# First unit's projections, squares and token split moved ahead in a Trainium2 kernel

## The chip, the cores and the metric
The kernel runs on all eight NeuronCores of one Trainium2 chip. Each core has TensorE (PE, matrix products into PSUM), VectorE (DVE), ScalarE (ACT), GpSimd (POOL) and SyncE (SP, which issues DMAs here). Each engine works through its own instructions in order and waits on semaphores that others raise. The cores share no work: core 2b takes one part of sequence b and core 2b+1 the other, 384 tokens each. The metric is the device time in microseconds of the slowest core, median of the runs.

## The reference
Four sequences of 512 tokens, 128 channels. First a sparse attention (here "attention A") with 16 query and 4 key heads, over the last 23 keys and every 23rd key before, then a layernorm. Then six layers, each an attention in windows of 32 tokens and a feed-forward part, then a last layernorm.

```python
x = _layernorm(x + attn_A(x, Wq, Wk, Wv, Wo))
y = x
for i in range(6):                         # DEPTH
    t = shift_tokens(y)                    # half of the channels come from the token before
    q, k, v = split(t @ Wqkv[i])           # 16 heads of 64
    q, k = l2norm(q) * qs, l2norm(k) * ksc
    q = q * cos * scale + rotate_half(q) * sin * scale
    k = k * cos / scale + rotate_half(k) * sin / scale
    y = local_attention(q, k, v) @ Wo[i] + y   # window of 32, looks one window back
    a, gate = split(layernorm(shift_tokens(y)) * g + b @ W1[i] + b1)
    y = a * gelu(gate) @ W2[i] + b2 + y
out = _layernorm(x + y)
```

## The kernel before
Everything of a core stays in SBUF. Channels lie on the partitions, tokens along the free axis. The 384 tokens form three chunks of 128 (`CHUNKS`) and twelve blocks of 32 (`BLOCKS_A`).

**Attention A** goes block by block (`w`). For each, TensorE turns the probabilities (`turn_a`), ScalarE copies them from PSUM into `paT` (`keep_turned`), and VectorE or GpSimd computes their low half (`lower_turned`: a 32-bit word is held as two bf16 parts, the low part being the word less its high part). VectorE has blocks 2, 5, 8 and 11, GpSimd the others; where VectorE has the block, GpSimd splits two projection weights of layer 0 instead (`lower_weights`). Then TensorE multiplies with the values (`mix_a(w)`, two blocks behind `turn_a`). After four blocks a chunk is complete, and its output projection, residual and layernorm follow, spread over later turns of the loops: `heads_a`, `out_project_a`, `residual_a`, `ln_centre_a` (centring product), `ln_square_a`, `ln_var_a` (variance product), `ln_rstd_a`, `first_x` (writes the chunk of `x`). `first_norm(t, since, stage)` puts a stage of chunk s into turn `t = 4*(s+1) + 2 + since`. ScalarE then shifts the tokens into `xs` (`first_tokens`), and GpSimd splits them (`lower_x`); chunk 0 is ready to be projected then.

**The layers** are a software pipeline of units. A unit n is a chunk and four of the sixteen heads; there are 12 units in a layer and 72 in all. Each engine runs `for step in STEPS` from -6 on and calls its stages in an order written out by hand; `unit(step, lead, stage)` works on unit `step + lead`. For a unit: TensorE projects queries and keys (`project(n, 0)` and `project(n, 1)`, 6 products each), ScalarE squares both (`squared`), GpSimd takes the squares' low halves (`lower_squares`), TensorE sums them; VectorE multiplies with sines and cosines (`products`); SyncE exchanges neighbouring partitions of the sine part by two DMAs (`cross`, into `crossed`), GpSimd adds (`add`, into `rsum`). Norms, scores, softmax, the product with the values (`mix`) and, chunk by chunk, the feed-forward part come in later steps.

The first unit's projections are in step -3, and the norm stages of chunks 1 and 2 that are left over stand in steps -3 to 4 (`norm_a(tick(step))`). On TensorE `fill` and `keep_clock` issue products with zeros (`filler`), whose results nothing reads, where the engine would stand idle.

Lines of the profile: L1060 and L1313 split turned weights of attention A on VectorE and GpSimd, L1258 splits projection weights, L1297 splits tokens, L520 is `mix_a`, L455 filler, L540 `ln_centre_a`, L544 `ln_var_a`, L599 `project`, L887 `squared`, L1120 `products`, L1082 `first_x`, L423 `cross`, L1273 `add`, L1265 `lower_squares`.

Of the kernel before, what the change touches and what calls it, by code (L numbers as in the profile page):

```python
# [41 lines left out]
BLOCKS_A = SLOTS // Q_A  # L42
# [78 lines left out]
def build(nc, ins, out):  # L121
    with ExitStack() as ctx:
# [328 lines left out]
        def _(pe):  # L451
# [99 lines left out]
            for w in range(BLOCKS_A):  # L551
# [3 lines left out]
                turn_a(w)  # L555
                if w >= LAG_A:
                    mix_a(w - LAG_A)
            for w in range(BLOCKS_A - LAG_A, BLOCKS_A):
                mix_a(w)


# [14 lines left out]
                    keep_clock(B_NORM, 1)  # L576

            banked = [0, 0, 0]

            def bank_read(c):  # L580

# [7 lines left out]

            def project(n, c):  # L590

                l, s, qd = place(n)
                weights_ready(n)
                bank_read(c)
                banked[c] += 1
                u = unused(l, s)
                for j in range(2):
                    for i, (a, b) in enumerate(PARTS):
                        last = pe.matmul(PS[:, B_PROJ + c, j * P + u:(j + 1) * P],  # L599
                                         part(w_qkv[:, l % 2, 2 * qd + j, c * P:(c + 1) * P], a), part(xs[:, tokens(s)], b)[:, u:],  # L600
                                         start=(i == 0), stop=(i == 2))
                last.then_inc(proj[c], 1)
# [156 lines left out]
            def z_variance(s):  # L759
                pe.wait_ge(z_sq, s + 1)  # L760
                pe.matmul(PS[:, Z_BANKS[s], P:2 * P], mean_w[:, :], lnt_a[:, 0, tokens(s)], start=True, stop=True).then_inc(z_var, 1)

            for step in STEPS:
                fill(step)
                first_last_norm(step, 1, z_variance)
                unit(step, -3, mix, 0)
                early_chunk(step, 4, up, 1, f_xn, f_gates)
                unit(step, 0, scores)
                chunk(step, 3, ln_centre)
                fill(step)  # L770
                unit(step, -3, mix, 1)
                unit(step, 1, spread_norms)
                early_chunk(step, 4, up, 0, f_gate, f_up)
                first_last_norm(step, 0, z_centre)
                chunk(step, 1, out_project, 0)
                norm_a(tick(step))
                chunk(step, 3, ln_var)
                unit(step, 1, values)
                chunk(step, 2, out_project, 2)
                fill(step)  # L780
                unit(step, 3, project, 1)
                unit(step, 2, sum_squares)
                chunk(step, 2, out_project, 3)
                chunk(step, 1, out_project, 1)
                early_chunk(step, 4, down)
                unit(step, 3, project, 0)
                fill(step)
# [14 lines left out]
        def _(act):  # L802
# [75 lines left out]
            keep_turned(BLOCKS_A - 1)  # L878


            def squared(n, c):
                act.wait_ge(proj[c], n + 1)
                if n >= R3:
                    act.wait_ge(sumsq, n - R3 + 1)
                l, s, qd = place(n)
                u = unused(l, s)
                act.activation(pairs_of(sq[:, n % R3, c, :])[:, :, u:], pairs_of(PS[:, B_PROJ + c, 0:COLS])[:, :, u:],  # L887
                               ACT.Square).then_inc(squares[c], 1)
# [86 lines left out]
            def z_rstds(s):  # L975
# [2 lines left out]
                act.wait_ge(z_ln, s + 1)  # L978
                act.activation(lnt_a[:, 2, tokens(s)], lnt_a[:, 1, tokens(s)], ACT.Exp, scale=-0.5).then_inc(z_rstd, 1)

            for step in STEPS:
                chunk(step, 5, next_tokens)
                early_chunk(step, 4, table, GELU)
                early_chunk(step, 4, gates)
                early_chunk(step, 4, table, LN_EXP)
                first_last_norm(step, 1, z_square)
                unit(step, -1, exponents)
                chunk(step, 3, ln_square)
                norm_a(tick(step))
                unit(step, -3, keep_heads)  # L990
                chunk(step, 3, ln_log)
                unit(step, 1, copy_values)
                chunk(step, 3, ln_rstd)
                unit(step, 3, squared, 1)
                next_rotary(step + 1, 4)
                first_last_norm(step, 2, z_rstds)
                unit(step, 2, log_norms)
                unit(step, 3, squared, 0)
                unit(step, 2, norms)
# [251 lines left out]
        @block.gpsimd  # L1251
        def _(pool):
            def lower_weights(i):

                l, hp = i // PAIRS, i % PAIRS
                pool.wait_ge(w_loaded[hp], 16 * (l + 1))
                words = w_qkv[:, l % 2, hp, :]
                pool.tensor_tensor(part(words, LOW), words, part(words, HIGH), ALU.subtract).then_inc(w_split, 1)  # L1258

            def lower_squares(n, c):  # L1260
                pool.wait_ge(squares[c], n + 1)
                l, s, qd = place(n)
                u = unused(l, s)
                words = sq[:, n % R3, c, :]
                pool.tensor_tensor(pairs_of(sq_lo[:, n % R3, c, :])[:, :, u:], pairs_of(words)[:, :, u:],  # L1265
                                   pairs_of(part(words, HIGH))[:, :, u:], ALU.subtract).then_inc(squares_lo[c], 1)

            def add(n, c):
                pool.wait_ge(cosined[c], n + 1)
                pool.wait_ge(lanes_crossed[n % R4], 32 * (n // R4 + 1))  # L1270
                l, s, qd = place(n)
                u = unused(l, s)
                pool.tensor_tensor(pairs_of(rsum[:, n % R4, c, :])[:, :, u:], pairs_of(rsum[:, n % R4, c, :])[:, :, u:],  # L1273
                                   pairs_of(crossed[:, n % R4, c, :])[:, :, u:], ALU.add).then_inc(rotsum[c], 1)

            def lower_norms(n):
                pool.wait_ge(rnorm, n + 1)
                if n >= R4:
                    pool.wait_ge(spread_norm, n - R4 + 1)
                pool.tensor_tensor(rn_lo[:, n % R4, :], rn[:, n % R4, 4:8], part(rn[:, n % R4, 4:8], HIGH), ALU.subtract).then_inc(rn_parts, 1)  # L1280

            def lower_values(n):
                pool.wait_ge(v_raw, n + 1)
                words = v_own[:, n % V_RING, :]
                pool.tensor_tensor(part(words, LOW), words, part(words, HIGH), ALU.subtract).then_inc(v_parts, 1)  # L1285

            def next_weights(step, first):

                l, hp = step // LAYER_UNITS + 1, step % LAYER_UNITS - first
                if 1 <= l < DEPTH and 0 <= hp < PAIRS:  # L1290
                    lower_weights(l * PAIRS + hp)

            def lower_x(m):

                pool.wait_ge(xs_spread, m + 1)
                words = xs[:, tokens(m) if m < CHUNKS else rest(m % CHUNKS)]
                pool.tensor_tensor(part(words, LOW), words, part(words, HIGH), ALU.subtract).then_inc(xs_ready, 1)  # L1297

            def next_tokens(m):
                if m < (DEPTH - 1) * CHUNKS:  # L1300
                    lower_x(m + CHUNKS)

            def z_add(m):
                s = m % CHUNKS
                if m >= (DEPTH - 1) * CHUNKS:
                    pool.wait_ge(f_res, m + 1)
                    pool.wait_ge(a_kept, CHUNKS)
                    pool.tensor_tensor(z_sums[:, tokens(s)], xm[:, 1:][:, tokens(s)], x1[:, tokens(s)], ALU.add).then_inc(z_base, 1)

            def lower_turned(w):  # L1310
                pool.wait_ge(a_p, w + 1)
                words = paT[0:KEYS_A, w % TURNED_A, :]
                pool.tensor_tensor(part(words, LOW), words, part(words, HIGH), ALU.subtract).then_inc(a_p_parts[1], 1)  # L1313

            for w in range(BLOCKS_A):
                if splitter(w) == 1:
                    lower_turned(w)
                else:
                    lower_weights(2 * (w // 3))
                    lower_weights(2 * (w // 3) + 1)  # L1320
            for step in STEPS:
                unit(step, 2, lower_squares, 0)
                chunk(step, 5, next_tokens)
                unit(step, 0, lower_values)
                unit(step, 1, add, 0)
                next_weights(step - 2, 1)
                chunk(step, 3, z_add)
                unit(step, 3, lower_squares, 1)
                first_norm(tick(step), 6, lower_x)
                unit(step, 2, lower_norms)  # L1330
                unit(step, 2, add, 1)
# [63 lines left out]
```

## Time and profile before

| | |
|---|---|
| median of 3 runs | 426.95 us (426.37 to 430.14) |
| profiled execution | 418.71 us |
| its span (first to last instruction of the slowest core, core 6) | 416.9 us |
| spans of the eight cores | 412.7 to 416.9 us |
| busy share of that span | PE 92%, DVE 86%, ACT 78%, POOL 70% |
| chain that ended last, by engine | PE 59%, ACT 24%, issue 6%, DVE 4% |
| granted TensorE clock, mean of core 6 | 0.984 |

The profile is of one execution, on the slowest core; other cores can be asked for. A row of a timeline gives start, duration, engine, line, operation and tiles, and in brackets how long the engine stood idle before and which instruction ended that. The chain that ended last is followed back from the last instruction: at each step to what released it, or to the instruction before it on its engine. TensorE's busy time counts fillers too, so it does not say how much of it is needed.

### The profile page before, as it was taken

How to read it: one execution, taken by the hardware profiler on the slowest of the kernel's cores; microseconds unless marked ns; L12 is line 12 of the kernel's file. 1: busy time of each engine (PE TensorE's matmuls, PEld its weight loads, DVE VectorE, ACT ScalarE, POOL GpSimd, SP SyncE). 2: the span in 40 equal slices, each digit the busy share in tenths (PEclk: the TensorE clock that was granted, in tenths of full speed). 3: DMA queues.
4: the chain of work that ended last, by engine and by line, in shares of the span. 5: the costliest groups of instructions: out<-in, count | busy, mean ns of one | idle time of the engine just before them, and what ended most of it. 6: DMA issues, size and time to landing. Idle time of an engine off the chain costs nothing.

```text
span 416.9 us, 23259 instructions; the slowest of 8 cores (412.7 to 416.9 us)
## 1 busy us (share of the span) xinstructions
PE 383.0 (92%) x8769; PEld 314.0 (75%) x8785; DVE 358.3 (86%) x1151; ACT 325.5 (78%) x1278; POOL 290.2 (70%) x513
## 2 busy tenths in 40 slices
PE   7877889999999999999999999999899899999896
PEld 3665656888788787878787888878787778787674
DVE  5875599999999998999998999999899889999713
ACT  3574487788889989798879898898989697978525
POOL 0475879878678886689785878967797857686200
PEclk9998999999999999999999999999999999999969
DMA  7800254544543444434344534444433433232000
GB/s 198 265 2 27 84 141 132 135 115 132 147 129 108 129 139 133 142 106 140 112 141 119 142 106 148 124 123 141 132 120 119 130 105 100 67 103 76 22 2 19
DMA packets 36108, 47.46 MB, mean 114 GB/s; under 512 B 6688, under 2 KB 24992, under 8 KB 36000
## 3 DMA queue, kind: packets, MB, share of 16 engines
q1 hardware_dynamic: 35424, 45.64, 36.8%
q8 instruction: 72, 1.18, 1.4%
q14 instruction: 36, 0.29, 0.3%
q10 hardware_dynamic: 576, 0.35, 0.3%
HBM read 18.24 MB, written 0.20 MB: 44 GB/s over the span
## 4 chain that ended last, share of the span: by engine, by line
PE 59%; ACT 24%; issue 6%; DVE 4%; DMA 2%; SPq 2%; POOL 1%; ACTq 0%; DVEq 0%; POOLq 0%
PE PS L699 12%; ACT L958 10%; PE PS L719 10%; PE PS L599 10%; ACT pe L912 5%; PE PS L668 5%; PE PS L612 4%; PE PS L642 4%; ACT gate L954 3%; PE PS L661 3%; PE PS L455 2%; DMA crossed<-rsin 2%; PE PS L729 2%; PE PS L735 2%; PE PS L627 1%
## 5 line engine op out<-in xcount | busy, mean ns | idle before, releaser
L1265 POOL TENSOR_TENSOR sq_lo<-sq 128x256 bf16<-128x256 f32 (+1 forms) x144 | 88.2, 613 | 51.1 <-ACT sq L887 51.1
L1273 POOL TENSOR_TENSOR rsum<-rsum,crossed 128x256 f32<-128x256 f32 (+1 forms) x144 | 99.8, 693 | 11.3 <-DMA crossed<-rsin 11.0
L912 ACT ACTIVATE pe<-sh,rn 128x64 f32<-128x64 f32 x288 | 96.2, 336 | 1.5 <-DVE sh L1148 0.9
L599 PE MATMUL PS<-xs,w_qkv 128*128 128x128 bf16 (+1 forms) x864 | 71.0, 216 | 9.4 <-ACT v_own L921 7.7
L887 ACT ACTIVATE sq<-PS 128x256 f32<-128x256 f32 (+1 forms) x144 | 52.6, 365 | 23.3 <-PE PS L599 21.9
L599 PEld LDWEIGHTS PS<-xs,w_qkv 128*128 128x128 bf16 x864 | 57.5, 99 | 16.7 <-issue 11.8
L699 PE MATMUL PS<-pT,v_before 32*128 32x64 bf16 x1584 | 64.6, 191 | 1.1 <-DVE pT L1171 0.6
L699 PE MATMUL PS<-pT,v_own 32*128 32x64 bf16 x1584 | 63.1, 189 | 0.1
L1120 DVE TENSOR_TENSOR rsin<-PS,rot 128x256 f32<-128x256 f32 (+1 forms) x144 | 57.1, 397 | 4.8 <-ACT sq L887 4.0
L699 PEld LDWEIGHTS PS<-pT,v_before 32*128 32x128 bf16 x1584 | 43.3, 94 | 17.8 <-issue 3.2
L1120 DVE TENSOR_TENSOR rsum<-PS,rot 128x256 f32<-128x256 f32 (+1 forms) x144 | 56.5, 393 | 0.0
L912 ACT ACTIVATION_READ_ACCUMULATOR pe<-sh,rn 128x1 f32 x288 | 54.2, 188 | 0.0
L719 PE MATMUL PS<-heads,wo 128*128 128x128 f32 (+1 forms) x288 | 49.4, 297 | 0.6 <-issue 0.6
L699 PEld LDWEIGHTS PS<-pT,v_own 32*128 32x128 bf16 x1584 | 45.4, 93 | 0.2 <-issue 0.2
L1285 POOL TENSOR_TENSOR v_own<-v_own 128x256 bf16<-128x256 f32 x72 | 44.6, 620 | 0.2 <-ACT v_own L921 0.2
L958 ACT ACT_TABLE_LOAD x34 | 43.6, 1283 | 0.6
L719 PEld LDWEIGHTS PS<-heads,wo 128*128 128x128 f32 x288 | 39.3, 198 | 2.6 <-issue 0.4
L1258 POOL TENSOR_TENSOR w_qkv<-w_qkv 128x384 bf16<-128x384 f32 x48 | 41.2, 862 | 0.0
L1164 DVE TENSOR_TENSOR pn<-pn 128x256 bf16<-128x256 f32 x72 | 41.0, 570 | 0.1
L1181 DVE TENSOR_SCALAR heads<-PS 64x64 f32<-64x64 f32 (+1 forms) x96 | 31.0, 343 | 9.7 <-PE PS L699 7.8
L921 ACT ACTIVATE v_own<-PS 128x256 f32<-128x256 f32 x72 | 27.3, 379 | 11.9 <-PE PS L612 11.0
L612 PE MATMUL PS<-w_qkv,xs 128*128 128x256 bf16 x216 | 36.5, 277 | 0.0
(129 smaller groups left out, 892.8 us busy)
## 6 DMA issues: line engine op xcount, KB each, us to landing
crossed<-rsin SPq DMA_DIRECT2D x144, 128.0 KB, 2.7
w_qkv<-in_w_qkv SPq DMA_DIRECT2D x48, 192.0 KB, 3.4
v_before<-v_own SPq DMA_DIRECT2D x72, 96.0 KB, 2.1
w<-in_w SPq DMA_DIRECT2D x18, 192.0 KB, 2.9
wo<-in_wo SPq DMA_DIRECT2D x12, 256.0 KB, 3.2
v_before<-v_own SPq DMA_DIRECT2D x48, 32.0 KB, 1.9
rot<-in_rot SPq DMA_DIRECT2D x1, 768.0 KB, 6.4
wq_a_sb<-in_wq_a ACTq DMA_DIRECT2D x1, 256.0 KB, 4.2
```

Of the source, the lines that this page charges most:

```text
L599: last = pe.matmul(PS[:, B_PROJ + c, j * P + u:(j + 1) * P], part(w_qkv[:, l % 2, 2 * qd + j, c * P:(c + 1) * P], a), part(xs[:, tokens(s) ...
L612: last = pe.matmul(PS[:, B_PROJ, 0:COLS], part(xs[:, tokens(s)], a), v_words[:, :, :, b], start=(i == 0), stop=(i == 2))
L699: last = pe.matmul(out[:, g, j, half], v[side][k, j * P:(j + 1) * P, a], p[k, j, side, b], start=(side == 0 and i == 0), stop=(side == 1 a ...
L719: last = pe.matmul(PS[:, f_bank(m), columns(s, F_MIX)], wo[:, l % 2, hp, :], heads[:, hp, rest(s)], start=(hp == 0), stop=(hp == PAIRS - 1))
L887: act.activation(pairs_of(sq[:, n % R3, c, :])[:, :, u:], pairs_of(PS[:, B_PROJ + c, 0:COLS])[:, :, u:], ACT.Square).then_inc(squares[c], 1)
L912: last = act.activation(pe_[:, n % R3, cols], sh[:, n % R3, cols], ACT.Exp, scale=rn[:, n % R4, 2 * j + h:2 * j + h + 1], accum_out=total[ ...
L958: act.preload_act_table_set(name)
L1120: dve.tensor_tensor(pairs_of(out[:, n % R4, c, :])[:, :, u:], pairs_of(PS[:, B_PROJ + c, 0:COLS])[:, :, u:], table, ALU.mult).then_inc((co ...
L1258: pool.tensor_tensor(part(words, LOW), words, part(words, HIGH), ALU.subtract).then_inc(w_split, 1)
L1265: pool.tensor_tensor(pairs_of(sq_lo[:, n % R3, c, :])[:, :, u:], pairs_of(words)[:, :, u:], pairs_of(part(words, HIGH))[:, :, u:], ALU.sub ...
L1273: pool.tensor_tensor(pairs_of(rsum[:, n % R4, c, :])[:, :, u:], pairs_of(rsum[:, n % R4, c, :])[:, :, u:], pairs_of(crossed[:, n % R4, c, ...
L1285: pool.tensor_tensor(part(words, LOW), words, part(words, HIGH), ALU.subtract).then_inc(v_parts, 1)
```

## The change
Five places, no instruction added or taken away:

- TensorE: `project(0, 0)` and `project(0, 1)` are called after `mix_a(10)` and ahead of `mix_a(11)`; in step -3 they are skipped (`begun` remembers what was called).
- ScalarE: `squared(0, 0)` and `squared(0, 1)`, queries first, stand ahead of the steps, so ahead of `ln_square_a(1)`, which is in step -3.
- GpSimd: `lower_x(0)` stands ahead of `lower_weights(6)` and `lower_weights(7)`.

```diff
-            for w in range(BLOCKS_A - LAG_A, BLOCKS_A):
+            for w in range(BLOCKS_A - LAG_A, BLOCKS_A - 1):
                 mix_a(w)
...
+            begun = []
...
             def project(n, c):
 
+                if (n, c) in begun:
+                    return
+                begun.append((n, c))
...
+            project(0, 0)
+            project(0, 1)
+            mix_a(BLOCKS_A - 1)
             for step in STEPS:
                 fill(step)
...
             def squared(n, c):
+                if (n, c) in begun:
+                    return
+                begun.append((n, c))
...
+            squared(0, 0)
+            squared(0, 1)
             for step in STEPS:
                 chunk(step, 5, next_tokens)
...
             def lower_x(m):
 
+                if m in begun:
+                    return
+                begun.append(m)
...
                 if splitter(w) == 1:
                     lower_turned(w)
                 else:
+                    if w == BLOCKS_A - 1:
+                        lower_x(0)
                     lower_weights(2 * (w // 3))
                     lower_weights(2 * (w // 3) + 1)
```

TensorE at the end of attention A, before: `paT,va_hi` rows are `mix_a`, the row that waits for `a_p_parts_dve` (VectorE's split) begins block 11; `xs,w_qkv` rows are the projections, six products each; `ya,centre_sb` is the centring product and `lnt_a,mean_w_sb` the variance product of chunk 1.

```order
L520 MATMUL PS<-va_hi,paT 128x9 [waits a_p_parts_dve]
...
L455 MATMUL PS<-filler 128x512 [waits loaded_const]
L455 MATMUL PS<-filler 128x512
L540 MATMUL PS<-ya,centre_sb 128x128 [waits a_y]
L455 MATMUL PS<-filler 128x512
L599 MATMUL PS<-xs,w_qkv 128x128 [waits xs_ready,w_split]
L599 MATMUL PS<-xs,w_qkv 128x128 x5
...
L455 MATMUL PS<-filler 128x512 x3
L544 MATMUL PS<-lnt_a,mean_w_sb 128x128 [waits a_sq]
```

The same place now (lines are those of the changed file, L603 is `project`):

```order
L603 MATMUL PS<-xs,w_qkv 128x128 [waits xs_ready,w_split,loaded_const]
L603 MATMUL PS<-xs,w_qkv 128x128 x5
L603 MATMUL PS<-xs,w_qkv 128x128 [waits xs_ready,w_split]
...
L520 MATMUL PS<-va_hi,paT 128x9 [waits a_p_parts_dve]
...
L455 MATMUL PS<-filler 128x512 x2
L540 MATMUL PS<-ya,centre_sb 128x128 [waits a_y]
L455 MATMUL PS<-filler 128x512 x4
L544 MATMUL PS<-lnt_a,mean_w_sb 128x128 [waits a_sq]
```

The twelve projection products went from between the centring and the variance product to ahead of block 11; four fillers now stand in a row between the two norm products.

GpSimd at the end of attention A, before: `paT` rows are splits of turned weights (blocks 9 and 10), `w_qkv` rows the weights 6 and 7, `xs` the tokens of chunk 0, `sq_lo` the low halves of unit 0's squares.

```order
L1313 TENSOR_TENSOR paT<-paT 76x512 [waits a_p] x2
L1258 TENSOR_TENSOR w_qkv<-w_qkv 128x384 [waits w_loaded_6]
L1258 TENSOR_TENSOR w_qkv<-w_qkv 128x384 [waits w_loaded_7]
L1297 TENSOR_TENSOR xs<-xs 128x128 [waits xs_spread]
L1265 TENSOR_TENSOR sq_lo<-sq 128x256 [waits k_squares]
```

And now:

```order
L1332 TENSOR_TENSOR paT<-paT 76x512 [waits a_p] x2
L1316 TENSOR_TENSOR xs<-xs 128x128 [waits xs_spread]
L1272 TENSOR_TENSOR w_qkv<-w_qkv 128x384 [waits w_loaded_6]
L1272 TENSOR_TENSOR w_qkv<-w_qkv 128x384 [waits w_loaded_7]
L1279 TENSOR_TENSOR sq_lo<-sq 128x256 [waits k_squares]
```

The tokens' split went ahead of the two weights' splits. VectorE's order is as it was: the split of block 11, unit 0's four products, the heads of chunk 2, `first_x` of chunk 1, then unit 1's products.

## Rows read from the trace of the kernel before

**Rows 1.** Cores: span and mean granted TensorE clock.
```profile
core 0: 416.6 us, clock 0.982
...
core 3: 412.7 us, clock 0.983
...
core 6: 416.9 us, clock 0.984
```

**Rows 2.** Timeline, VectorE of core 3: start, duration, then the instruction.
```profile
36.88 0.42 DVE L1120 TENSOR_TENSOR rsin<-PS,rot 128x256 f32<-128x256 f32 x1 [2.92 <-ACT sq L887]
```

**Rows 3.** Timeline, VectorE of core 0.
```profile
28.86 0.73 DVE L1060 TENSOR_TENSOR paT<-paT 76x512 bf16<-76x512 f32 x1 [0.39 <-ACT paT L837]
...
34.28 1.59 DVE L1060 TENSOR_TENSOR paT<-paT 76x512 bf16<-76x512 f32 x1 [1.40 <-ACT paT L837]
39.25 0.42 DVE L1120 TENSOR_TENSOR rsin<-PS,rot 128x256 f32<-128x256 f32 x1 [3.38 <-ACT sq L887]
```

**Rows 4.** Timeline, VectorE of core 6.
```profile
27.86 1.39 DVE L1060 TENSOR_TENSOR paT<-paT 76x512 bf16<-76x512 f32 x1
...
36.91 0.42 DVE L1120 TENSOR_TENSOR rsin<-PS,rot 128x256 f32<-128x256 f32 x1 [2.52 <-ACT sq L887]
37.49 0.42 DVE L1120 TENSOR_TENSOR rsin<-PS,rot 128x256 f32<-128x256 f32 x1 [0.16 <-ACT sq L887]
...
39.52 0.29 DVE L1082 TENSOR_TENSOR x<-PS,lnt_a 128x128 f32<-128x128 f32 x1
```

**Rows 5.** Waits, core 6, 30 to 62 us: total, times, longest.
```profile
POOL rsum L1273 <- DMA crossed<-rsin: 3.7, 3, 1.7
```

**Rows 6.** Chain that ended last, core 6: start, length, what.
```profile
32.82 1.58 DVE paT L1060
...
37.07 0.39 ACT sq L887
...
38.54 4.05 DMA crossed<-rsin
```

**Rows 7.** Timeline, TensorE of core 6.
```profile
34.44 0.18 PE L520 MATMUL PS<-va_hi,paT 76*128 76x9 bf16 x1 [1.69 <-DVE paT L1060]
...
35.19 0.38 PE L540 MATMUL PS<-ya,centre_sb 128*128 128x128 f32 x2
35.41 0.38 PE L455 MATMUL PS<-filler 128*128 128x512 bf16 x1
35.63 1.41 PE L599 MATMUL PS<-xs,w_qkv 128*128 128x128 bf16 x12
...
38.11 0.64 PE L544 MATMUL PS<-lnt_a,mean_w_sb 128*128 128x128 f32 x2
...
39.59 0.51 PE L599 MATMUL PS<-xs,w_qkv 128*128 128x128 bf16 x6
```

**Rows 8.** Windows, core 6: length, PE, PEld, DVE, ACT, POOL busy, PEclk, DMA, GB/s.
```profile
33.00:34.00 1.00, 0.00 (x0) 0.00 (x0) 1.00 (x1) 0.00 (x0) 1.00 (x3) 1.00 0.00 0
36.00:37.00 1.00, 1.00 (x11) 0.98 (x10) 0.09 (x1) 0.38 (x1) 0.10 (x1) 0.50 0.00 0
...
43.00:44.00 1.00, 0.00 (x0) 0.00 (x0) 0.45 (x2) 0.25 (x1) 1.00 (x3) 1.00 0.28 105
44.00:46.00 2.00, 1.78 (x25) 1.18 (x27) 1.16 (x5) 0.69 (x3) 1.62 (x5) 1.00 0.00 0
```

**Rows 9.** Timeline, GpSimd of core 6.
```profile
27.82 2.09 POOL L1258 TENSOR_TENSOR w_qkv<-w_qkv 128x384 bf16<-128x384 f32 x2
...
32.20 1.61 POOL L1258 TENSOR_TENSOR w_qkv<-w_qkv 128x384 bf16<-128x384 f32 x2
33.77 0.85 POOL L1297 TENSOR_TENSOR xs<-xs 128x128 bf16<-128x128 f32 x1
```

**Rows 10.** Line L1297, core 6: duration in ns, least, median, most.
```profile
L1297 POOL TENSOR_TENSOR xs<-xs x18: 355/404/847, 33.8 to 363.5; 128x128 bf16<-128x128 f32 x13, 128x96 bf16<-128x96 f32 x5
```

**Rows 11.** Tile crossed, core 6, 37 to 42.5 us, four transfers.
```profile
DMA to landing us min/median/max: 2.0/2.0/4.0
```

More of the change, by code:

```diff
@@ L878, in _ @@
             keep_turned(BLOCKS_A - 1)
+            begun = []
             def squared(n, c):
+                if (n, c) in begun:
+                    return
+                begun.append((n, c))
                 act.wait_ge(proj[c], n + 1)
@@ L1291, in next_weights @@
                     lower_weights(l * PAIRS + hp)
+            begun = []
             def lower_x(m):
+                if m in begun:
+                    return
+                begun.append(m)
                 pool.wait_ge(xs_spread, m + 1)
```

## The prediction, made before the changed kernel ran

> **What bounds the kernel now.** I read the list of cores first, then each core's first rotary product, then the chain of waits, and last the engines' rows between 32 and 40 us. Times of rows are those of the profiled execution, on core 6 unless another is named.
>
> The cores end 4.2 us apart [rows 1], and most of that is made at the start. Core 3 multiplies the first sine at 36.88, core 0 at 39.25 [rows 2, 3]; their spans are 412.7 and 416.6 us. So 2.37 us of late start are found again at the end, with some more. I take it that a shift before the first unit is carried through: the units follow one another by semaphores, and nothing in them waits for a fixed time. Core 6 starts early, at 36.91 [rows 4], and still ends last at 416.9; between 30 and 62 us its GpSimd waited three times, 3.7 us in all, for a crossing transfer [rows 5].
>
> On core 6 the chain into the first unit is [rows 4, 6]: the split of block 11's turned weights on VectorE (L1060, 32.82, 1.58 us), the last product of attention A, two fillers, the norm's centring product, a filler, the first unit's 12 projection products, ScalarE's square of the second projection (37.07), the second sine product (37.49), the crossing transfer. On TensorE the reader is to see two things [rows 7]. It stood idle for 1.69 us before the last product began at 34.44, with nothing to do but wait for that split. And the 12 products that start at 35.63 took 1.41 us, where six took 0.51 later, at 39.59. The granted clock says why [rows 8]: after the idle stretch (no busy time from 33 to 34) it is 0.50 from 36 to 37, the 1.2 GHz level.
>
> GpSimd [rows 9] splits two weights (32.20 to 33.81) and only then the first tokens (33.77 to 34.62), which the projections need.
>
> **First tokens ahead of two weights.** GpSimd now starts the tokens at 32.20. Alone the split takes 0.36 to 0.40 us, beside VectorE's split it took 0.85 [rows 9, 10]. VectorE starts at 32.82, so I take 0.40: done at 32.60, at the latest at 33.05. The two weights follow; unit 3 alone reads them, and they only have to be done when GpSimd's next step (the squares' low halves) can start. Cost nothing.
>
> **Projections ahead of the last product.** TensorE is through with block 10 at about 32.6, so 12 products start at 32.66 to 33.1. At the 2.4 GHz level they take at most 2 x 0.51 = 1.02 us: done by 33.7 to 34.1. Both lie in the idle gap that ended at 34.44, so mix of block 11 waits no longer for them; and their 1.41 us are gone from behind it.
>
> **Squares ahead of a norm.** ScalarE has nothing from 32.8 on. Two squares of 0.39 us [rows 6] are done by 34.1 to 34.5, and the norm's square behind them starts after 35. Nothing is pushed.
>
> **The split of block 11** becomes what ends last. Here GpSimd's new order matters. VectorE's split takes 0.73 us when it gets through at once (28.86, core 0 [rows 3]), 1.39 us when it starts 0.04 us after a weight's split does (27.86 and 27.82 [rows 4, 9]), and 1.58 us when it starts 0.62 us after one does (32.82 and 32.20 [rows 6, 9]). In the second case it ended 0.6 us behind the first weight and the second weight was late: it was let in between. In the third it ended 0.6 us behind both. It will now start about 0.25 us after the first of the two weights (32.57), between those cases and nearer to the second: let in at 32.57 + 0.80 = 33.37, done 0.73 later, at 34.1, against 34.4 now. That is 0.3 us gained. If it is let in behind both, it is done at 32.57 + 1.61 + 0.73 = 34.9.
> The Trainium skill (SBUF — State Buffer, section "SBUF: two separate sides") states that VectorE, with two operands in SBUF, and GpSimd share one pair of ports under an exclusive lock, held for a whole instruction, and that the other fully blocks. By that rule VectorE goes in when the first weight's split is over, as taken here; the 1.58 us row shows that it can also wait for two.
>
> **What follows from it.** Two paths leave this split.
> The crossing: both squares are there, so the two sines (0.42 each) run from 34.15 to 35.0, and the crossing can be issued at 35.0; now the second sine ends at 37.9 (37.49 [rows 4]). That is 2.9 us earlier.
> The norm of the second chunk, which stands ahead of unit 1's products on VectorE and ahead of unit 1's projections on TensorE: the last product starts at 34.15; the centring product came 0.75 us behind it (34.44 to 35.19 [rows 7]), so at 34.9. Then four fillers stand in a row, where there was one filler, the projections and three. A step of TensorE here is 0.22 us at full clock (35.19, 35.41, 35.63): the variance product starts at 34.9 + 0.22 + 4 x 0.22 = 36.0, not 38.11. From there the chunk's first x came 1.41 us later (38.11 to 39.52 [rows 4, 7]); that product at full clock is up to 0.2 shorter. So 37.2 to 37.4 against 39.52: 2.1 to 2.3 us earlier. VectorE is free by then: from the second sine to first x all its work took 2.03 us (37.49 to 39.52), and 34.58 + 2.03 is 36.6.
> Unit 1 hangs on the second path, so the pipeline moves by the smaller of the two, **2.2 us**. This stands on the clock staying up. TensorE is now idle for at most 0.1 to 0.5 us before the projections and 0.1 to 0.8 behind them. A stretch as long as 43 to 44 us without any busy time was followed by a clock of 1.00 from 44 to 46 [rows 8]; 1.69 us was not.
>
> **The sum.** Core 6 goes from 416.9 to 414.7. Core 0 took 4.97 us from the start of its split to its first sine (34.28 to 39.25 [rows 3]) where core 6 took 4.09 (32.82 to 36.91), so its slow clock cost 0.88 more, and it gains up to 3.1: 413.5 to 414.4. Core 6 stays last, so the profiled execution goes from 418.71 to 416.5. The median, 426.95, lies 2% above the profiled time; 2.2 x 1.02 = 2.2 off it gives **424.7 us**, 0.5% faster.
>
> **The rivals.**
> 1. The clock falls all the same, because TensorE is still without work before and behind the projections. Then centring product and fillers take 0.44 each, twice 0.22: 34.9 + 5 x 0.44 = 37.1 for the variance product, first x at 38.5, 1.0 us gained: 425.9. For it: all idle time there is not gone. Against it: its longest piece falls below the second that did no harm.
> 2. GpSimd keeps both weights ahead of VectorE's split, as in the 1.58 us row: it is done at 34.9. Everything behind it is 0.8 us later: 1.4 gained, 425.5.
> 3. The start is not carried to the end: 427.0. Against it speak cores 0 and 3.
> 4. More than this: the late first crossing of core 6 (4.05 us instead of the usual 2.0 [rows 6, 11]) does not come back, core 6 gains another 1.4, and core 0 sets the end at 413.5 with 3.4 gained: 423.5. Whether a landing is late looks like chance; it came once on this transfer of four.
> 5. Slower: the late landings come on other transfers. Place: the crossings of units 1 to 4, which GpSimd's additions wait for. Price: 4.05 - 2.0 = 2.05 us at most each. Core 6 paid 3.7 already [rows 5]. It decides when the slowest core waits for landings more than 3.7 + 2.2 = 5.9 us; with two more late ones in full it is 4.1 - 2.2 = 1.9 slower: 428.9. For it: crossings start elsewhere against the other traffic. Against it: the same number of transfers runs in the same order.
>
> **How the numbers follow.** The forecast gets 0.55, rival 1 0.14, rival 2 0.10, rival 3 0.06, rival 4 0.09, rival 5 0.06. The range goes from rival 4 (423.5, less 0.6, as the lowest of the three runs lies 0.6 below the median) to rival 3 with as much on top: 422.9 to 427.6; left out are most of rival 5 and the tails. A measurement of this kernel tells about 1% from no change, that is 4.3 us. Rival 4 with the spread of the runs reaches beyond it in part, which with the tail of the forecast makes 0.07 for faster; rival 5 needs a third late landing for slower, 0.03; the rest, 0.90, lies within 1%.
>
> **What the changed profile would show.** The 12 projection products begin at 32.6 to 33.1 and TensorE's idle time before block 11's product shrinks below 0.8 us. The granted clock stays at 1.00 from 35 to 39; at 0.50 there, rival 1. VectorE's split of block 11 takes about 1.3 us; near 2.1, rival 2. The first crossing is issued near 35.0, the second chunk's first x starts near 37.3, and unit 1's sine follows at once. Every core's first sine is 2.9 us or more earlier relative to its split of block 11, while spans shrink by 2 to 3. The prediction is wrong if these times come and the spans do not shrink, or if first x moves by less than a microsecond at a clock of 1.00.

## The result and the profile after

The changed kernel took 429.57 us (median of 19 runs, 426.02 to 433.09); the kernel before took 429.38 us over 19 runs beside it (422.28 to 434.45). That is no change that these runs can tell: the medians' ratio is 1.0004, and the forecast of 424.7 us with its range up to 427.6 missed. Two later studies, on two chips, gave medians of 426.01 against 428.54 and 427.36 against 429.82, 0.994 both times. The ratio over the runs that count as fast was 1.02 (95% interval 1.013 to 1.0269), 0.977 (0.9712 to 0.9828) and 0.9898 (0.9829 to 0.9966), and these three disagree, as runs with few and with many cores at a lower clock stand among the fast ones.

In 154 of the 173 runs whose cores were recorded, some cores have a mean granted clock near 0.91 instead of near 0.98, always both cores of a pair (0 and 1, 2 and 3, and so on), and how many pairs differs from run to run. So cores are compared below with cores of like mean clock: 0.96 and more, "high", or 0.90 to 0.93, "low"; the few others are left out. The list of cores after shows both [rows 1]:

```profile
core 2: 426.2 us, clock 0.918
...
core 4: 424.6 us, clock 0.915
core 5: 423.8 us, clock 0.917
core 6: 413.3 us, clock 0.982
core 7: 412.5 us, clock 0.988
```

Most of the 13.7 us between core 2 and core 7 arise in the first half of the run. Windows of both (length; busy PE, PEld, DVE, ACT, POOL; granted clock; DMA), first core 2:

```profile
80.00:120.00 40.00, 39.66 (x914) 33.62 (x908) 36.06 (x116) 31.73 (x125) 26.88 (x52) 0.81 0.45 119
...
200.00:300.00 100.00, 94.36 (x2406) 80.16 (x2404) 92.48 (x307) 85.68 (x349) 76.83 (x141) 1.00 0.45 129
```

then core 7:

```profile
80.00:120.00 40.00, 38.23 (x998) 32.52 (x998) 37.65 (x126) 34.45 (x139) 30.51 (x58) 1.00 0.42 130
...
200.00:300.00 100.00, 94.69 (x2410) 80.23 (x2409) 93.45 (x312) 86.73 (x354) 76.69 (x141) 1.00 0.42 128
```

At 0.81 core 2 gets through 914 products in 40 us, core 7 through 998; from 200 us on they are alike (2406 and 2410). The Trainium skill (TensorE: Matmul & The Clock Gate, Part 1) states that a peak-current limiter takes a whole die to 13/16; the size agrees with 0.81, but here cores 4 and 5 had it while 6 and 7 of the same die had not, and the measurement decides.

The place of the change, core 7, whose clock stayed up. VectorE's timeline (start, duration, instruction, idle time before and its releaser) answers to [rows 4]:

```profile
33.90 1.92 DVE L1074 TENSOR_TENSOR paT<-paT 76x512 bf16<-76x512 f32 x1 [1.42 <-ACT paT L844]
35.72 0.73 DVE L1134 TENSOR_TENSOR rsin<-PS,rot 128x256 f32<-128x256 f32 x2
38.87 0.29 DVE L1096 TENSOR_TENSOR x<-PS,lnt_a 128x128 f32<-128x128 f32 x1 [0.92 <-ACT lnt_a L854]
```

GpSimd there [rows 9]:

```profile
33.27 0.40 POOL L1316 TENSOR_TENSOR xs<-xs 128x128 bf16<-128x128 f32 x1
33.63 1.61 POOL L1272 TENSOR_TENSOR w_qkv<-w_qkv 128x384 bf16<-128x384 f32 x2
```

And TensorE there [rows 7]:

```profile
33.82 0.88 PE L603 MATMUL PS<-xs,w_qkv 128*128 128x128 bf16 x12
35.88 0.18 PE L520 MATMUL PS<-va_hi,paT 76*128 76x9 bf16 x1 [1.18 <-DVE paT L1074]
...
37.71 0.38 PE L544 MATMUL PS<-lnt_a,mean_w_sb 128*128 128x128 f32 x2
```

The projections stand in the gap as meant, and the sines run as soon as VectorE is free. But VectorE's split of block 11 now takes 1.92 us instead of 1.58. It starts 0.27 us into GpSimd's two weights, they end at 35.24, and it ends 0.58 us after that: it stood behind both. TensorE waited 1.18 us for it. On core 6 the same wait was 1.20 us, and there its clock fell to 0.50, the 1.2 GHz level. Windows of core 6 [rows 8]:

```profile
35.00:36.00 1.00, 0.06 (x2) 0.00 (x0) 1.00 (x1) 0.48 (x2) 1.00 (x2) 1.00 0.00 0
36.00:37.00 1.00, 0.50 (x13) 0.46 (x15) 1.00 (x4) 0.00 (x0) 1.00 (x2) 0.73 0.00 0
37.00:38.00 1.00, 1.00 (x4) 0.82 (x4) 0.96 (x4) 0.00 (x0) 0.22 (x1) 0.50 0.00 0
```

and VectorE of core 6:

```profile
34.26 1.95 DVE L1074 TENSOR_TENSOR paT<-paT 76x512 bf16<-76x512 f32 x1 [1.40 <-ACT paT L844]
...
40.87 0.29 DVE L1096 TENSOR_TENSOR x<-PS,lnt_a 128x128 f32<-128x128 f32 x1 [2.52 <-ACT lnt_a L854]
```

From the start of the split to the second chunk's first x core 7 takes 4.97 us, core 6 6.61; before, core 6 took 6.70 [rows 4]. This stretch, "split to first x", is the measure of what follows.

### The profile page after: what moved, and what is told of

The parts are those of the page before. It is cut to its first block, busy times and chain, and to the rows that moved or that the text cites. A ratio compares the mean times of both kernels' runs of the same rounds, so it can differ in the third digit from the quotient of the medians.

```text
span 426.2 us, 23275 instructions; the slowest of 8 cores (412.5 to 426.2 us)
## 1 busy us (share of the span) xinstructions
PE 398.3 (93%) x8785; PEld 324.9 (76%) x8785; DVE 359.4 (84%) x1151; ACT 327.1 (77%) x1278; POOL 288.8 (68%) x513
## 3 DMA queue, kind: packets, MB, share of 16 engines
q8 instruction: 72, 1.18, 1.4%
## 4 chain that ended last, share of the span: by engine, by line
PE 61%; ACT 20%; POOL 7%; issue 7%; DVE 3%; DMA 2%; SPq 0%; ACTq 0%; POOLq 0%; DVEq 0%
PE PS L703 11%; PE PS L603 9%; PE PS L723 9%; ACT L970 8%; PE PS L672 5%; PE PS L616 4%; PE PS L646 4%; ACT pe L924 4%; PE PS L455 4%; PE PS L665 2%; POOL sq_lo L1279 2%; POOL rsum L1287 2%; ACT gate L966 2%; PE PS L733 2%; PE PS L739 2%
## 5 line engine op out<-in xcount | busy, mean ns | idle before, releaser
L1279 POOL TENSOR_TENSOR sq_lo<-sq 128x256 bf16<-128x256 f32 (+1 forms) x144 | 86.9, 604 | 58.8 <-ACT sq L899 58.4
L603 PE MATMUL PS<-xs,w_qkv 128*128 128x128 bf16 (+1 forms) x864 | 73.1, 221 | 9.0 <-ACT v_own L933 7.2
L603 PEld LDWEIGHTS PS<-xs,w_qkv 128*128 128x128 bf16 x864 | 59.3, 101 | 16.3 <-issue 11.4
L703 PE MATMUL PS<-pT,v_before 32*128 32x64 bf16 x1584 | 65.8, 193 | 0.9 <-DVE pT L1185 0.6
L703 PE MATMUL PS<-pT,v_own 32*128 32x64 bf16 x1584 | 64.4, 191 | 0.0
L723 PE MATMUL PS<-heads,wo 128*128 128x128 f32 (+1 forms) x288 | 51.5, 306 | 0.4 <-issue 0.4
L703 PEld LDWEIGHTS PS<-pT,v_own 32*128 32x128 bf16 x1584 | 46.4, 95 | 0.0
L723 PEld LDWEIGHTS PS<-heads,wo 128*128 128x128 f32 x288 | 41.0, 206 | 2.7 <-issue 0.4
L1178 DVE TENSOR_TENSOR pn<-pn 128x256 bf16<-128x256 f32 x72 | 38.7, 538 | 0.1
L616 PE MATMUL PS<-w_qkv,xs 128*128 128x256 bf16 x216 | 38.0, 286 | 0.0
```

Of the source, the lines that this page charges most:

```text
L603: last = pe.matmul(PS[:, B_PROJ + c, j * P + u:(j + 1) * P], part(w_qkv[:, l % 2, 2 * qd + j, c * P:(c + 1) * P], a), part(xs[:, tokens(s) ...
L616: last = pe.matmul(PS[:, B_PROJ, 0:COLS], part(xs[:, tokens(s)], a), v_words[:, :, :, b], start=(i == 0), stop=(i == 2))
L703: last = pe.matmul(out[:, g, j, half], v[side][k, j * P:(j + 1) * P, a], p[k, j, side, b], start=(side == 0 and i == 0), stop=(side == 1 a ...
L723: last = pe.matmul(PS[:, f_bank(m), columns(s, F_MIX)], wo[:, l % 2, hp, :], heads[:, hp, rest(s)], start=(hp == 0), stop=(hp == PAIRS - 1))
```

## The experiments

The theory after the result, A: VectorE's split pays for GpSimd's order; TensorE's clock falls in the wait for it; what is left of the earlier first x is carried to the end. Rival B: the change brings the lower clock of whole cores, or its gain is eaten later. The table has all runs. Its columns: VectorE's split of block 11; split to first x, mean of the eight cores of one profiled execution; cores whose clock fell to 0.50 around block 11; mean end of high and of low cores against the kernel before on the same chip, with the standard error over cores; the median, and in brackets that of before.

| kernel | split, us | to first x | fell | high | low | median |
|---|---|---|---|---|---|---|
| before (first profile) | 1.55-1.60 | 7.08 | 8 of 8 | | | |
| e1 before again | 1.59-1.60 | 7.30 | 8 | 0.0 ± 0.5 | +0.3 ± 0.4 | 429.28 (428.54) |
| changed (first profile) | 1.92-1.95 | 5.79 | 3 | | | 429.57 (429.38) |
| e2 changed again | 1.92-1.96 | 5.94 | 5 | -1.4 ± 0.5 | -0.6 ± 0.3 | 426.01 (428.54) |
| e11 changed, third | 1.93-1.96 | 6.35 | 7 | -1.6 ± 0.7 | -1.7 ± 0.3 | 427.36 (429.82) |
| e3 weights later | 0.75-0.76 | 4.00 | 0 | -2.9 ± 0.6 | -3.6 ± 0.3 | 424.26 (428.54) |
| e4 fillers in the gap | 1.95-1.96 | 5.40 | 0 | -1.0 ± 0.5 | -2.6 ± 0.4 | 425.57 (428.54) |
| e5 tokens first only | 1.92-1.95 | 7.74 | 8 | -0.3 ± 0.3 | +0.9 ± 0.5 | 428.02 (427.07) |
| e6 no token move | 1.56-1.59 | 7.42 | 8 | -0.4 ± 0.3 | -0.6 ± 0.3 | 427.81 (427.07) |
| e7 weights later only | 0.72 | 6.00 | 7 | -2.1 ± 0.4 | -0.5 ± 0.3 | 428.62 (427.07) |
| e8 fewer fillers | 0.75-0.77 | 3.76 | 1 | -3.4 ± 0.3 | -3.6 ± 0.3 | 425.56 (427.07) |
| e12 the same again | 0.75-0.76 | 3.73 | 0 | -4.3 ± 0.6 | -3.7 ± 0.4 | 424.99 (429.82) |
| e9 tokens between | 1.15-1.19 | 5.16 | 4 | 0.0 ± 0.9 | -0.7 ± 0.6 | 429.36 (427.71) |
| e10 weight in halves | 0.86-0.88 | 4.10 | 0 | -0.8 ± 0.8 | -2.2 ± 0.6 | 425.82 (427.71) |

**Both kernels again.** e1 is the kernel before, e2 and e11 the changed one, unaltered.

> The kernel before, unchanged, for the span and the granted clock of each core in every run; the runs shown so far give only the slowest core's time. Theory A (the change shortens the start a little, and the slowest core's time is set by cores whose clock is near 0.91): cores with a mean clock above 0.96 end at 412 to 418 us, cores below 0.93 at 423 to 429, and about half of the cores are below 0.93, as in the changed kernel (98 of 152 core executions there lie below 0.95). Theory B (the change itself brings the lower clock): at most a third of the cores are below 0.95 here. In the profile, the split of block 11 starts 6.7 to 7.6 us ahead of the second chunk's first x.

> The changed kernel, unchanged, beside the kernel before on the same chip. Theory A: cores above 0.96 end 0.4 to 2 us earlier than those of the kernel before, cores below 0.93 as well, the share of cores at the lower clock is the same within a tenth, and the time is between 0.99 and 1.00 of before. Theory B: the share of cores at the lower clock is higher by a quarter or more and the time is 1.01 to 1.03 of before. Split of block 11 to first x: 5.0 to 5.4 us where the clock holds, 6.6 where it falls to 0.50.

> The changed kernel once more, beside the next kernel. Theory A (about 1.4 us earlier first x, carried to the end): cores at a mean clock of 0.96 and more end 1.0 to 1.8 us before those of the kernel before, cores at 0.90 to 0.93 0.3 to 1.2 us; the median of the slowest core within 1% of the kernel before. Rival (no gain at all, as the two medians of the first study, 429.57 and 429.38, would have it): both groups of cores within 0.4 us of before.

e1 gives 1.0006 of before (0.9932 to 1.0079), so the two columns tell a difference of about 1 us. In e2 and e11 the change gains 1.4 to 1.6 us on high cores and 0.6 to 1.7 on low ones, about as much as its first x: 7.08 and 7.30 before, 5.79, 5.94 and 6.35 after. The first 19 runs of the changed kernel do not show it: their high cores end at 415.4 us and their low ones at 425.2, as late as those of the kernel before in the later studies (414.9 to 415.7 and 424.7 to 425.5). The cores of the kernel before were not recorded beside those runs, so whether the change gained there stays open. Low cores were 85 of 152 in the first 19 runs of the changed kernel, 22 of 64 in e2 and 44 of 56 in e11, and 52 of 88 and 55 of 88 for before beside the last two: no sign that the change brings them, though the share in e2 is further off than the tenth that was expected. (Of the 152, 86 lie below 0.95, not the 98 that e1's expectation counts.)

**Weights 6 and 7 later.** The changed kernel, with both split behind the first unit's squares:

```diff
                     if w == BLOCKS_A - 1:
                         lower_x(0)
+                        continue
...
                 unit(step, 2, lower_squares, 0)
+                if step == -2:
+                    lower_weights(PAIRS - 2)
+                    lower_weights(PAIRS - 1)
```

> The changed kernel, with the splits of weights 6 and 7 moved on GpSimd from ahead of unit 0's squares to behind them, so that GpSimd has nothing to do beside VectorE's split of block 11. Theory A (that split waits for both weights, 1.95 us instead of 0.73, and this is what the prediction missed): the split takes 0.73 us, the first sine starts 1.2 us earlier after the split's start, TensorE's idle time before block 11's product falls from 1.2 to under 0.2 us, the clock does not fall to 0.50 on any core, split to first x 3.8 to 4.2 us, and cores above 0.96 end 1.2 to 2 us earlier than with the changed kernel. Rival (the split is long by itself, or the delayed weights hold up unit 3): split still over 1.3 us, or spans unchanged.

The ratio is 0.9881 (0.9847 to 0.9915). VectorE of core 6:

```profile
34.01 0.76 DVE L1074 TENSOR_TENSOR paT<-paT 76x512 bf16<-76x512 f32 x1 [1.40 <-ACT paT L844]
35.33 0.76 DVE L1134 TENSOR_TENSOR rsin<-PS,rot 128x256 f32<-128x256 f32 x2 [0.56 <-ACT sq L899]
37.82 0.29 DVE L1096 TENSOR_TENSOR x<-PS,lnt_a 128x128 f32<-128x128 f32 x1 [0.24 <-ACT lnt_a L854]
```

Alone, the split takes 0.76 us. At a clock of 1.00 the stretch to first x is 3.80 to 3.82 against the 4.97 of the changed kernel's core 7: 1.17 less, and the split is 1.92 - 0.76 = 1.16 shorter. The whole of it is GpSimd's order. The first sine gained less than the 1.2 us expected: it starts 1.32 us behind the start of the split instead of 1.82 to 1.85, as it now waits 0.56 us for ScalarE's squares.

**Fillers in the gap.** Five fillers between the projections and block 11's product:

```diff
             project(0, 1)
+            keep_clock(A_T, 5)
             mix_a(BLOCKS_A - 1)
```

> The changed kernel with five fillers on TensorE between unit 0's projections and block 11's product, 1.1 us of work with zeros in the gap of 1.2 us. Theory A (the clock falls on some cores because of the idle time left there): no core falls to 0.50 between 35 and 40 us, split of block 11 to first x 4.9 to 5.4 us on all cores, cores above 0.96 end 0 to 1 us earlier than with the changed kernel on average. Rival (the fall comes from something else, or the fillers hold up the product): falls as often as without, or first x later by up to 0.3 us on every core.

The split is as long as in the changed kernel, but no clock falls, and first x comes at 5.40 on every core (all at 0.81 in this profile), as in the changed kernel's cores at 0.81 that did not fall (5.37). Those that fell took 6.34 to 6.66. So the fall costs 1.2 to 1.6 us, beside the 1.2 of the split. That the fillers keep the clock up is shown at 0.81 alone, where 10 of 14 cores of the changed kernel fell. At the end low cores are 2.0 us ahead of e2's, but high ones 0.4 behind, where 0 to 1 us ahead was expected.

**Tokens first only**, in the kernel before:

```diff
                 else:
+                    if w == BLOCKS_A - 1:
+                        lower_x(0)
                     lower_weights(2 * (w // 3))
```

> The kernel before with one part of the change: GpSimd splits the first tokens ahead of weights 6 and 7; projections and squares stay where they were. Theory A (VectorE's split of block 11 pays for GpSimd's order: the tokens push both weights beside it, and it goes in behind both): VectorE's split takes 1.90 to 1.96 us instead of 1.58 to 1.60, TensorE is idle for 2.0 us before block 11's product instead of 1.69, its clock falls to 0.50 on all cores, split to second chunk's first x 7.3 to 7.7 us, spans 0 to 0.5 us longer than before. Rival R (the tokens' place is harmless; the projections' move changes the split's length in some other way): split 1.58 to 1.60, split to first x 6.9 to 7.3, spans as before.

Theory A held: the part that was costed at nothing makes VectorE's split 0.36 us longer, and first x 0.4 to 0.7 later. The ends do not tell it from the kernel before (-0.3 and +0.9). VectorE, then TensorE of core 6:

```profile
34.28 1.95 DVE L1060 TENSOR_TENSOR paT<-paT 76x512 bf16<-76x512 f32 x1 [1.34 <-ACT paT L837]
```

```profile
36.29 0.18 PE L520 MATMUL PS<-va_hi,paT 76*128 76x9 bf16 x1 [2.04 <-DVE paT L1060]
```

**No token move**, the changed kernel with GpSimd's two weights ahead of the tokens again:

```diff
-                    if w == BLOCKS_A - 1:
-                        lower_x(0)
```

> The changed kernel without its part on GpSimd: both weights are split first, then the first tokens, and the projections ahead of block 11's product wait for them. Theory A: VectorE's split takes 1.58 to 1.60 us again, but the projections begin only at the end of the tokens' split, 0.2 to 0.3 us behind VectorE's split, after an idle stretch of about 1.7 us; the clock falls on all cores, the 12 products take 1.4 us, and block 11's product starts about 1.7 us later than in the kernel before. The first x of the second chunk comes 6.5 to 7.5 us behind the start of the split; spans as before or up to 1 us longer, 1 to 2 us longer than the changed kernel's. Rival R (the order on GpSimd hardly matters beside the moved projections): split to first x 5 to 6.6 us and spans like the changed kernel's.

TensorE of core 6 is idle for 2.01 us until the tokens are there, and the 12 products take 1.44 behind it (0.90 to 1.44 on the eight cores, where 1.4 was expected):

```profile
35.65 1.44 PE L603 MATMUL PS<-xs,w_qkv 128*128 128x128 bf16 x12 [2.01 <-POOL xs L1316]
```

The split to first x is no shorter than in the kernel before. The projections' move gains nothing there unless the tokens move as well.

**Weights later only**, in the kernel before:

```diff
-                else:
+                elif w < BLOCKS_A - 1:
                     lower_weights(2 * (w // 3))
...
+                if step == -2:
+                    lower_weights(PAIRS - 2)
+                    lower_weights(PAIRS - 1)
```

> The kernel before with weights 6 and 7 split behind the first unit's squares' low halves; nothing moves on TensorE or ScalarE. Theory A (most of what is lost at the start is VectorE's split standing behind the weights, and the clock that falls in the wait for it): VectorE's split takes 0.73 to 0.76 us, TensorE's idle stretch before block 11's product shrinks from 1.69 to about 0.85 us, the clock stays at its upper level on most cores, split to first x 4.6 to 5.2 us at a clock of 1.00, spans 1.5 to 2.5 us shorter than before. Rival B (the gain of the kernel with weights later comes from the projections' move; without it they still stand between the norm's products): the clock falls as before, split to first x above 6 us, spans less than 1 us shorter.

Neither theory held in full. The split is at 0.72 and TensorE's wait at 0.82, as A said, but the clock fell all the same on seven cores, as B said. Windows of core 6:

```profile
34.00:35.00 1.00, 0.46 (x13) 0.42 (x14) 0.48 (x1) 0.00 (x0) 0.00 (x0) 0.81 0.00 0
35.00:36.00 1.00, 1.00 (x7) 0.68 (x6) 0.00 (x0) 0.15 (x1) 0.00 (x0) 0.80 0.00 0
36.00:37.00 1.00, 1.00 (x12) 1.00 (x11) 0.00 (x0) 0.39 (x2) 0.00 (x0) 0.50 0.06 16
```

On core 4, which waited 0.82 us too, the clock stayed at 1.00. So the gain of e3 needs both: the weights out of VectorE's way, and the projections where TensorE would stand idle.

**Fewer fillers**, e3 with three of the four fillers between centring and variance product left out (one call of `fill` in step -2, two in step -3):

```diff
-                fill(step)
+                if step != -2:
+                    fill(step)
...
-                fill(step)
+                if step != -3:
+                    fill(step)
```

> The changed kernel with weights 6 and 7 behind the first unit's squares' low halves, and three of the four fillers between the second chunk's centring and variance products left out. If the variance product ended last (theory A): split to first x 0.1 to 0.3 us shorter than the 3.80 (clock 1.00) and 4.17 (clock 0.81) with the fillers, as VectorE's rotary products end 0.24 us before first x there; spans the same within 0.3 us. Rival C: without the fillers TensorE is idle for 0.7 us there, the clock falls, and split to first x grows by 0.3 to 1 us.

> The kernel with weights 6 and 7 behind the first unit's squares and three fillers fewer, again. Theory A: split to first x 3.58 us at a clock of 1.00, 3.79 at 0.81; cores end 3.0 to 3.9 us before those of the kernel before in both groups, 1.8 to 2.8 us before those of the changed kernel; median of the slowest core 2.5 to 4 us below before. Rival (the 3.4 us of its first runs were a matter of which cores ran at the lower clock): cores of like clock less than 2 us apart from before.

First x came 0.23 us earlier at a clock of 1.00 (3.57 and 3.58) and 0.4 at 0.81 (3.77 to 3.79). On one core of sixteen the clock fell, from 34 us on, ahead of the place of the fillers and with no wait of over 0.31 us in the rows from 31 us on; what made it fall stays open. e12's cores end 4.3 and 3.7 us before those of the kernel before and 2.7 and 2.0 before those of e11, the changed kernel on the same chip, so it is faster than both; its ratio to before is 0.9834 (0.9779 to 0.9888). That it beats e3 is not shown.

**Who goes next.** Two orders on GpSimd in the changed kernel: weight 6, tokens, weight 7 (e9), and tokens, weight 6 in two halves, weight 7 (e10).

```diff
+                    lower_weights(2 * (w // 3))
                     if w == BLOCKS_A - 1:
                         lower_x(0)
-                    lower_weights(2 * (w // 3))
                     lower_weights(2 * (w // 3) + 1)
```

```diff
                 words = w_qkv[:, l % 2, hp, :]
+                if i == PAIRS - 2:
+                    half = words.shape[-1] // 2
+                    begin = w_qkv[:, l % 2, hp, 0:half]
+                    pool.tensor_tensor(part(begin, LOW), begin, part(begin, HIGH), ALU.subtract)
+                    words = w_qkv[:, l % 2, hp, half:2 * half]
```

> The changed kernel with GpSimd's order weight 6, first tokens, weight 7. VectorE's split of block 11 starts 0.6 us after weight 6's. Theory Q (VectorE goes in behind what runs on GpSimd and the one instruction that GpSimd has next): it goes in behind weight 6 and the tokens, split 1.15 to 1.25 us, weight 7 is the late one (1.2 to 1.4 us). Rival P (let in as soon as the running instruction ends, the prediction's reading): split 0.75 to 0.85, the tokens late. Rival S (behind all that GpSimd has in a row): split 1.9 to 2.0. With Q the projections start when the tokens are done, TensorE's idle stretches are under 0.7 us, the clock stays up on most cores, split to first x 4.3 to 4.7 us and spans 1.5 to 2.5 us shorter than before.

> The changed kernel with weight 6 split in two halves, one instruction each, ahead of weight 7; the tokens stay ahead of all. VectorE's split starts 0.24 to 0.27 us after the first half's. Theory Q (behind the running instruction and the one that GpSimd has next): it goes in behind both halves, split 1.15 to 1.25 us instead of 1.92 to 1.96, and weight 7 is the late one. Rival P (let in when the running instruction ends): 0.75 to 0.85. Rival S (behind all in a row): 1.9 to 2.0. With Q TensorE is idle for about 0.4 us before block 11's product, the clock stays up, split to first x 4.2 to 4.6 us, spans 1.5 to 2.5 us shorter than before.

GpSimd of core 7 in e9, where VectorE's split ran from 33.42 to 34.58:

```profile
32.79 0.83 POOL L1272 TENSOR_TENSOR w_qkv<-w_qkv 128x384 bf16<-128x384 f32 x1
33.58 0.40 POOL L1316 TENSOR_TENSOR xs<-xs 128x128 bf16<-128x128 f32 x1
33.93 1.29 POOL L1272 TENSOR_TENSOR w_qkv<-w_qkv 128x384 bf16<-128x384 f32 x1
```

and of core 7 in e10, where it ran from 34.22 to 35.08:

```profile
33.98 0.51 POOL L1275 TENSOR_TENSOR w_qkv<-w_qkv 128x192 bf16<-128x192 f32 x1
34.45 1.76 POOL L1277 TENSOR_TENSOR w_qkv<-w_qkv 128x192 bf16<-128x192 f32 x2
```

In e9 it ended 0.60 us behind the tokens and weight 7 was the late one (1.29): Q held for the split, P and S fell. In e10 it ended 0.59 behind the first half alone: P held there, and Q and S fell. No rule of the three fits both. What Q was to bring in e9 did not come: TensorE waited 0.77 us for the tokens, and the clock fell on four cores of eight, where it was to stay up on most.

Both also gave less at the end than at the start, as far as four runs each tell. e9's first x was 2 us earlier than before, its cores' ends 0.0 and 0.7; e10's was 3 us earlier, its ends 0.8 and 2.2 (four cores of its slowest run, 438.08 us, had a mean clock of 0.83 to 0.85 and are in neither group). In e9 GpSimd waited for crossings between 30 and 62 us on seven cores, 10.3 us in all (e10: eight cores, 11.1; e2: five, 3.9; e3: two, 4.4). Tile crossed, core 6 of e9, 36 to 46 us, four transfers [rows 11]:

```profile
DMA to landing us min/median/max: 2.0/2.4/4.8
```

Whether the order or the chip of these four runs each makes the landings late was not tried.

## Why the prediction was wrong, step by step

**The base.** 426.95 was the median of three runs; over 19 it was 429.38. Of the 4.9 us between forecast and measurement 2.4 lie here; the rest is the gain of 2.2, which the two medians don't show, and the 0.2 by which the changed kernel's is higher. And "2.2 x 1.02" took the distance from the profiled 418.71 to the median for a scale. What lies between is the low cores: the profile had none [rows 1], and they end some 10 us later. A first x that comes earlier is worth as much on them, no 2% more, but it had to be asked what it is worth on them.

**First tokens ahead: "cost nothing".** Its time was right (0.40 us), the step failed: it pushes both weights 0.36 us further beside VectorE's split. e5 has this part alone: 1.95 against 1.59.

**"Let in between" failed.** The forecast took 1.3 us, and the place where VectorE starts within GpSimd's first weight for what decides. It was 1.92 to 1.96 on all 24 cores of the three profiles: GpSimd kept both weights ahead of it. Rows of the kernel before that the forecast did not draw on speak against its reading: core 7 at block 8 starts its split 0.56 us into the first of two weights, as late as block 11 does, and is let in between. VectorE, then GpSimd:

```profile
28.98 0.86 DVE L1060 TENSOR_TENSOR paT<-paT 76x512 bf16<-76x512 f32 x1 [0.40 <-ACT paT L837]
```

```profile
28.42 2.07 POOL L1258 TENSOR_TENSOR w_qkv<-w_qkv 128x384 bf16<-128x384 f32 x2
```

The 0.73 of core 0 [rows 3] was no split that gets through at once either; it starts 0.75 us into a weight that takes 0.83 (though 0.73 is indeed what the split takes alone, as e3 and e7 show). So the start does not decide, and the rows of block 11 itself, behind both weights on eight cores of eight, were the ones to go by. The Trainium skill's rule that VectorE blocks for whole instructions of GpSimd (SBUF — State Buffer, "SBUF: two separate sides") agrees with every row: beside GpSimd block 11's split ends 0.57 to 0.62 us behind the end of one of them. What decides which one stays open.

**Projections and squares** held: 12 products in 0.86 to 0.88 us at a clock of 1.00 (at most 1.02 forecast), the sines directly behind the split. The crossing's two sines ended 2.58 us behind the start of the split on core 6 (36.11 + 0.73 - 34.26) against 5.09 before (37.49 + 0.42 - 32.82): 2.5 us earlier, 2.9 forecast.

**The clock "staying up" failed** on 15 of 24 cores. Its condition, under 0.8 us of idle time, was not met: 1.11 to 1.20. e7, which fell on seven cores with 0.82 to 0.85, and e9, which fell on four with 0.77, show that the condition would not have been enough by itself, so the comparison with 43 to 44 us [rows 8] was too weak a ground. Rivals 1 and 2, priced apart, came together: on the cores that fell most of the forecast 2.2 is gone (6.34 to 6.66 against 6.70 to 7.63 before), on the others it is core 6's 6.70 less 4.97, 1.7 us, against the 1.4 of rival 2.

**"Carried to the end"** held in the main in the profiles; the cores of the first 19 runs, above, are the open end. From first x to the end high cores took 374.0 us in the mean of the profile before and 373.0, 373.3 and 373.2 in the three of the changed kernel; low cores took 383.8, 383.1 and 383.5 after and 383.2 in e1. e9 and e10 are the exception (377.4 and 376.4 on high cores). Rival 5 did not come in the changed kernel: four cores waited for crossings between 30 and 62 us, 3.4 us in all, against four and 8.4 before. Rival 4's "another 1.4" does not follow from its 4.05 - 2.0 = 2.05, but core 0 sets its end, so its 423.5 stands.

**The sum.** The pipeline moved by 7.19 - 6.03 = 1.2 us in the mean of the profiles, not 2.2. Two terms were mis-sized: VectorE's split took 1.92 to 1.96 us instead of 1.3, and the fall of the clock, put at nothing in the sum, took 1.2 to 1.6 on 15 cores of 24. The 1.2 are 0.3% of 428 us, within the 1% to which the forecast gave 0.90.

## What to carry to other kernels

Before an instruction of one engine is put ahead of two others on GpSimd, ask which VectorE instruction runs beside them, and read what it took at that very place on every core, not at the place that looks nearest. A gap is closed by taking away what is waited for. Work that was moved into it left 1.1 to 1.2 us of waiting, and the clock stayed up on 9 cores of 24; with the wait gone as well it stayed up on 8 of 8. Each half alone gave a third of what both gave (1.2 us, 1.2 us, 3.2 us of split to first x). A base of three runs and a profile in which every core has the full clock do not tell what the slowest core of other runs is bound by.

## What was not expected of the hardware

VectorE's split of block 11 (76x512) took 0.72 to 0.77 us alone and 0.86, 1.15, 1.58 or 1.95 beside GpSimd, by the order and size of GpSimd's instructions alone. TensorE's clock fell to 0.50 on 32 of 32 cores behind waits of 1.69 to 2.05 us, on 15 of 24 behind 1.11 to 1.20, on 7 of 8 behind 0.82 to 0.85, on 4 of 8 behind 0.77, and on 1 of 40 where none of these waits is listed. So the length of the wait alone does not order the falls. The lower clock of 0.81 came on pairs of cores: the mean clock was under 0.95 on both cores of a pair or on neither, in all 692 pairs of the 173 runs. In the profiles it lasted from 9 to 13 us until 168 to 174 us, on cores 6 and 7 of e12 from 187 to 351, some 160 us each time. Cores that had it ended some 10 us later, more than any edit here gained.
